# A message-passing kernel: ScalarE's queue fetches 16 of the gathered chunks row by row

## What was changed

In layer two 11 chunks (every 64th from 103) and in layer four 5 chunks (every 128th from 167) leave GpSimd's list. ScalarE's queue fetches them row by row, 8 rows to a block: four blocks per tile in layer two (one after the copy of line 485, three after the store), two per tile after the store in layer four. They land in two slots in the scratch buffer, which now lies right behind the ring in one tensor, so that a product can address either by an offset. The table of offsets has a row per layer (before: one for even and one for odd layers). At the start ScalarE loads three more small arrays of row indices, and VectorE scales them and writes 16 more table entries.

```diff
+OWN_EVERY = {1: 64, LAYERS: 128}
+OWN_FROM = {1: 103, LAYERS: 167}
+OWN_CHUNKS = {i: list(range(OWN_FROM[i], CHUNKS - 30, OWN_EVERY[i])) for i in (1, LAYERS)}
+OWN_BLOCKS = {1: 4, LAYERS: 2}
+OWN_SEMS = 4
...
+def by_rows(L):
+    return ROW_CHUNKS + OWN_CHUNKS.get(L, [])
...
-        poff = sb("poff", [R // 2 + 1, TILES * JP], I32)
+        poff = sb("poff", [32 * LAYERS + 1, TILES * JP], I32)
...
-        ring = sb("ring", [P, RPAD * W])
+        both = sb("both", [P, RPAD * W + 3840])
+        ring = both[:, 0:RPAD * W]
...
-        scr = sb("scr", [P, 3840])
+        scr = both[:, RPAD * W:RPAD * W + 3840]
...
+        own_at = [2320 + D * u for u in range(2)]
...
                     for c in range(R if L == 0 else 0, CHUNKS):
-                        if c in ROW_CHUNKS:
+                        if c in by_rows(L):
                             continue
...
+                for i in OWN_CHUNKS:
+                    e0 = (OWN_FROM[i] + 1 - OWN_EVERY[i]) * P
+                    if k == 0 or i == LAYERS:
+                        a.dma_start(sidx_own[i][:, k, :], of[e0:e0 + len(OWN_CHUNKS[i]) * OWN_EVERY[i] * P]
+                                    .rearrange("(m c e) -> m c e", c=OWN_EVERY[i], e=P)[:, OWN_EVERY[i] - 1, :])\
+                            .then_inc(s_sidx_in, 16)
...
+            def own_rows(L, t, u0, u1):
+                per = P // 8
+                nodes, table = (N, H[1]) if L < LAYERS else (2 * N, MSG)
+                flat = table.rearrange("(a n) d -> a (n d)", a=1).bitcast(U8)
+                for u in range(u0, u1):
+                    m, p0 = (t * OWN_BLOCKS[L] + u) // per, (t * OWN_BLOCKS[L] + u) % per * 8
+                    if m >= len(OWN_CHUNKS[L]):
+                        return
+                    if p0 == 0 and m >= 2:
+                        a.wait_ge(s_agg, L * TILES + last_reader(OWN_CHUNKS[L][m - 2]) + 1)
+                    _, rows = nc.values_load_multi_w_load_instructions(
+                        sidx_own[L][m:m + 1, L // LAYERS, p0:p0 + 8], engines=(mybir.EngineType.Activation,),
+                        min_val=0, max_val=(nodes - 1) * 4 * D,
+                        skip_runtime_bounds_check_because="the indices of the edges' sources")
+                    for e in range(8):
+                        a.dma_start(scr[p0 + e:p0 + e + 1, own_at[m % 2]:own_at[m % 2] + D].bitcast(U8),
+                                    flat[:, bass.ds(rows[e], 4 * D)]).then_inc(s_own[m % OWN_SEMS], 16)
...
                         act_turned(a, L, k, q)
+                        if L in OWN_CHUNKS and t == 0:
+                            all_stored(a, L)
+                        if L == 1:
+                            own_rows(L, t, 0, 1)
...
                             store_rows(a, H[L + 1], Hs[:, t * D:(t + 1) * D], t, stored(t))
+                            if L == 1:
+                                own_rows(L, t, 1, OWN_BLOCKS[1])
...
                             store_rows(a, out, ot[:, q, :], t, stored(t))
+                            own_rows(L, t, 0, OWN_BLOCKS[LAYERS])
...
             for m, c in enumerate(ROW_CHUNKS):
                 step(v.memset(slot_of[:, c:c + 1], row_slot(m) * W))
+            for i in OWN_CHUNKS:
+                for m, c in enumerate(OWN_CHUNKS[i]):
+                    step(v.memset(slot_of[32 * i:32 * i + 1, c:c + 1], RPAD * W + own_at[m % 2]))
...
+                            own_landed = len([r for r in OWN_CHUNKS.get(L, []) if r <= c])
+                            if own_landed > own_waited:
+                                pe.wait_ge(s_own[(own_landed - 1) % OWN_SEMS], own_count(L, own_landed - 1))
+                                own_waited = own_landed
-                            i = pe.matmul(ps[q][0:TN, 0:n], onehot[:, q, j, :], ring[:, bass.ds(offs[j], n)],
+                            i = pe.matmul(ps[q][0:TN, 0:n], onehot[:, q, j, :], both[:, bass.ds(offs[j], n)],
```

More of the change, by code:

```diff
@@ L48 @@
 SPREAD, SLACK = 0.05, 2.0
+assert not [c for i in (1, LAYERS) for c in OWN_CHUNKS[i] if c in ROW_CHUNKS]
 assert TN * TILES == N and FGROUPS * FG <= CP and FROW0 * W >= TILES * W and LASTE < P
@@ L92, in rows_sem, with gathered @@
     return (g + shift(L) // GRP) % (R // GRP) if g < MAIN else R // GRP + g - MAIN
-def gathered(cs):
-    return 16 * len([c for c in cs if c not in ROW_CHUNKS])
+def by_rows(L):
+    return ROW_CHUNKS + OWN_CHUNKS.get(L, [])
+def gathered(L, cs):
+    return 16 * len([c for c in cs if c not in by_rows(L)])
 def rows_count(L, c):
     mine = rows_sem(L, c)
-    return sum(gathered(cs) for i in range(L + 1) for g, cs in enumerate(GROUPS_OF)
+    return sum(gathered(i, cs) for i in range(L + 1) for g, cs in enumerate(GROUPS_OF)
                if rows_sem(i, cs[0]) == mine and (i, g) <= (L, GROUP_OF[c]))
@@ L110, in slot, with own_count @@
     return row_slot(ROW_CHUNKS.index(c)) if c in ROW_CHUNKS else (c + shift(L)) % R
+def own_count(L, m):
+    return sum(16 * P for i in OWN_CHUNKS for r in range(len(OWN_CHUNKS[i]))
+               if r % OWN_SEMS == m % OWN_SEMS and (i, r) <= (L, m))
 def row_count(L, m):
@@ L200, in gnn @@
         usc = sb("usc", [P, 2, 2, LU])
-        sidx = sb("sidx", [NRC, 2, P], I32)
+        sidx = sb("sidx", [64 + len(OWN_CHUNKS[LAYERS]), 2, P], I32)
+        sidx_sp = sidx[0:NRC, :, :]
+        sidx_own = {1: sidx[32:32 + len(OWN_CHUNKS[1]), :, :], LAYERS: sidx[64:64 + len(OWN_CHUNKS[LAYERS]), :, :]}
         lns = sb("lns", [TN, XB, 6])
         lnm = sb("lnm", [TN, XB, 3])
-        scr = sb("scr", [P, 3840])
+        scr = both[:, RPAD * W:RPAD * W + 3840]
         def cut(at, n):
@@ L221, in gnn @@
         late_src = cut(LG * HEADS * TN, 4 * LG * TN).rearrange("p (i c n) -> p i c n", i=4, n=TN)
-        edge_row = [cut(2300 + 40 * k, HEAD).bitcast(I32) for k in range(2)]
+        edge_row = [cut(2262 + HEAD * k, HEAD).bitcast(I32) for k in range(2)]
+        own_at = [2320 + D * u for u in range(2)]
         src_rel, is_late = cut(2400, HEAD), cut(2440, HEAD)
@@ L249, in gnn @@
         jrow = scr[0:1, 2 * CP + 1020:2 * CP + 1020 + 450]
-        slot_of = wrel[0:R // 2 + 1, :, :, :].rearrange("p r k n -> p (r k n)")[:, 0:CHUNKS].bitcast(I32)
+        slot_of = wrel[0:32 * LAYERS + 1, :, :, :].rearrange("p r k n -> p (r k n)")[:, 0:CHUNKS].bitcast(I32)
         assert 2 * CP + 1470 <= 3840 and TILES * BLOCKS == 350
@@ L309, in gnn @@
         s_row = [sem(f"s_row{u}") for u in range(ROW_SEMS)]
+        s_own = [sem(f"s_own{u}") for u in range(OWN_SEMS)]
         s_dv = sem("s_dv")
@@ L598, in _ @@
             general = flag_of(sp)
-            sp.wait_ge(s_sidx, 2)
+            sp.wait_ge(s_sidx, 4)
             with sp.If(general == 0):
@@ L611, in _ @@
                             _, rows = nc.values_load_multi_w_load_instructions(
-                                sidx[m:m + 1, L // LAYERS, p0:p0 + 16], engines=(mybir.EngineType.SP,),
+                                sidx_sp[m:m + 1, L // LAYERS, p0:p0 + 16], engines=(mybir.EngineType.SP,),
                                 min_val=0, max_val=(nodes - 1) * 4 * D,
@@ L737, in _ @@
                 e0 = (ROWS_FROM + 1 - ROWS_EVERY) * P
-                a.dma_start(sidx[:, k, :], of[e0:e0 + NRC * ROWS_EVERY * P]
+                a.dma_start(sidx_sp[:, k, :], of[e0:e0 + NRC * ROWS_EVERY * P]
                             .rearrange("(m c e) -> m c e", c=ROWS_EVERY, e=P)[:, ROWS_EVERY - 1, :])\
                     .then_inc(s_sidx_in, 16)
+                for i in OWN_CHUNKS:
[4 more added lines that the diff above has]
+                            .then_inc(s_sidx_in, 16)
             a.wait_ge(s_e_src, 48)
@@ L784, in units @@
                     unit_rows(u)
+            def own_rows(L, t, u0, u1):
[15 more added lines that the diff above has]
+                                    flat[:, bass.ds(rows[e], 4 * D)]).then_inc(s_own[m % OWN_SEMS], 16)
             general = flag_of(a)
+            a.wait_ge(s_sidx, 4)
             with a.If(general == 0):
@@ L962, in _ @@
             step(v.tensor_scalar(slot_of, slot_of, R - 1, None, ALU.bitwise_and))
-            v.wait_ge(s_sidx_in, 32)
-            step(v.scalar_tensor_tensor(sidx[:, 1, :], sidx[:, 0, :], 2.0, sidx[:, 1, :], ALU.mult, ALU.add))
+            v.wait_ge(s_sidx_in, 80)
+            for of in (sidx_sp, sidx_own[LAYERS]):
+                step(v.scalar_tensor_tensor(of[:, 1, :], of[:, 0, :], 2.0, of[:, 1, :], ALU.mult, ALU.add))
             own()
             step(v.tensor_scalar(slot_of, slot_of, float(W), None, ALU.mult))
-            for k in range(2):
-                v.tensor_scalar(sidx[:, k, :], sidx[:, k, :], float(4 * D), None, ALU.mult).then_inc(s_sidx, 1)
+            for of, k in ((sidx_sp, 0), (sidx_sp, 1), (sidx_own[1], 0), (sidx_own[LAYERS], 1)):
+                v.tensor_scalar(of[:, k, :], of[:, k, :], float(4 * D), None, ALU.mult).then_inc(s_sidx, 1)
             own()
@@ L1304, in _ @@
                     n = W if L == 0 else D
-                    waited = 0
```

(5 more changed lines are left out.)

## The program it belongs to

```python
h = relu(layernorm(x)); h[0] = mask_embed
for i in range(3):
    agg = segment_sum(h[src], dst, 6250) / deg
    z = batchnorm(agg @ Wl[i] + b[i] + h @ Wr[i])
    h = (relu(z) if i != 2 else z) + h
x = x + h
f = relu(layernorm(x))
msgs = edge_nn(f[src], W_rel[rel], b_rel[rel])       # computed per node and relation, then gathered
agg = segment_sum(msgs, dst, 6250)
x = x + mlp(lstm_gates(agg))
```

## Where the time went without the edit

| what | value |
|---|---|
| time, median of 3 runs | 3876.04 us (3874.64 to 3876.76) |
| time of the profiled execution | 3876.35 us |
| span of the profiled execution | 3874.5 us |
| TensorE (PE) busy | 3021.4 us, 78% |
| GpSimd (POOL) busy | 2900.0 us, 75% |
| VectorE (DVE) busy | 1369.8 us, 35% |
| ScalarE (ACT) busy | 888.5 us, 23% |
| chain that ended last | POOL 73%, issue 24%, PE 2%, DMA 1% |

### Profiler output for the unedited kernel

One profiled execution on the slowest core, in us unless ns is written; L12 is line 12 of the kernel. 1 busy time (PEld: TensorE's weight loads), 2 busy tenths in 40 slices (PEclk: granted clock), 3 DMA queues, 4 the chain that ended last, 5 costly groups with the idle time before them and its releaser, 6 DMA issues.

```text
span 3874.5 us, 60346 instructions
## 1 busy us (share of the span) xinstructions
PE 3021.4 (78%) x12911; PEld 2252.4 (58%) x12911; DVE 1369.8 (35%) x3866; ACT 888.5 (23%) x2117; POOL 2900.0 (75%) x3076
## 2 busy tenths in 40 slices
PE   4677676666877777777788889889988778788777
PEld 3455565555555555555556666666666556566665
DVE  7787777777211111111122222222222222222221
ACT  4665555555000000000011111111111111111111
POOL 6777777777777777777777777777777777777775
PEclk7888888888878888888899999999998998988898
DMA  7444444444434444343444444444443444343343
GB/s 195 115 116 115 115 115 115 117 114 115 127 115 115 115 115 115 114 115 115 118 121 129 128 129 128 129 128 130 128 127 114 115 115 115 114 115 115 115 115 93
DMA packets 217211, 464.60 MB, mean 120 GB/s; under 512 B 67150, under 2 KB 112168, under 8 KB 216854
## 3 DMA queue, kind: packets, MB, share of 16 engines
q0 software_dynamic: 146880, 401.28, 36.2%
q10 hardware_dynamic: 44032, 41.56, 3.6%
q1 hardware_dynamic: 25942, 17.85, 1.9%
HBM read 428.42 MB, written 32.00 MB: 119 GB/s over the span
## 4 chain that ended last, share of the span: by engine, by line
POOL 73%; issue 24%; PE 2%; DMA 1%; ACT 0%; DVE 0%; ACTq 0%; POOLq 0%; DVEq 0%
POOL ring L668 73%; PE ps L1330 1%; DMA ring<-h_dram,idx 0%; PE pC L444 0%; PE pD L453 0%; DMA ring<-msg_dram,idx 0%; PE pB L429 0%; PE pD L454 0%; PE pB L462 0%; DMA onehot<-in_dst_dram 0%; DMA ring<-in_x_dram,idx 0%; ACT scr L516 0%; DMA msg_dram<-scr 0%; PE pD L469 0%; PE pC L462 0%
## 5 line engine op out<-in xcount | busy, mean ns | idle before, releaser
L1330 PE MATMUL ps<-ring,onehot 128*125 x7200 | 2053.5, 427 | 524.9 <-DMA ring<-h_dram,idx 286.1
L1330 PEld LDWEIGHTS ps<-ring,onehot 128*125 128x125 f32 x7200 | 1390.4, 207 | 1016.9 <-issue 828.8
L668 POOL DMA_INDIRECT ring<-h_dram,idx x1472 | 1391.7, 945 | 448.7 <-issue 448.1
L668 POOL DMA_INDIRECT ring<-in_x_dram,idx x765 | 725.2, 948 | 242.3 <-issue 232.9
L668 POOL DMA_INDIRECT ring<-msg_dram,idx x736 | 698.2, 949 | 226.7 <-issue 223.7
L1004 DVE SCALAR_TENSOR_TENSOR onehot<-dstf,bound,pI 128x2250 f32<-128x2250 f32 x200 | 511.6, 2558 | 40.6 <-issue 40.6
L485 ACT COPY tT<-pA 128x500 f32<-128x500 f32 (+1 forms) x200 | 104.0, 520 | 1507.1 <-PE pA L422 1506.1
L774 ACT ACTIVATE ring<-ring,usc 128x256 f32<-128x256 f32 x782 | 401.9, 588 | 30.4 <-DVE usc L1043 30.3
L540 DVE TENSOR_SCALAR aggn<-ps,rdeg 125x256 f32<-125x256 f32 x150 | 72.6, 484 | 863.3 <-PE ps L1330 861.6
L1022 DVE BATCH_NORM_STATS2 ust<-ring 128x6 f32<-128x256 f32 x782 | 282.3, 413 | 162.2 <-DMA ring<-in_x_dram,idx 138.4
L422 PE MATMUL pA<-ident,aggn 125*128 125x125 f32 x400 | 94.2, 324 | 269.6 <-DVE aggn L540 268.9
(11 more groups left out here) (170 smaller groups left out, 2182.6 us busy)
## 6 DMA issues: line engine op xcount, KB each, us to landing
ring<-h_dram SPq DMA_DIRECT2D x4352, 1.0 KB
ring<-in_x_dram SPq DMA_DIRECT2D x2176, 1.0 KB
ring<-msg_dram SPq DMA_DIRECT2D x2176, 1.0 KB
ring<-h_dram,idx POOLq DMA_INDIRECT x1472, 2.8
ring<-in_x_dram,idx POOLq DMA_INDIRECT x765, 2.8
ring<-msg_dram,idx POOLq DMA_INDIRECT x736, 2.8
h_dram<-Hs ACTq DMA_DIRECT2D x100, 112.0 KB
msg_dram<-scr ACTq DMA_DIRECT2D x50, 224.0 KB
```

What stands on the lines that cost most here:

```text
L668: g.indirect_dma_start(ring[:, at:at + D], None, table, bass.IndirectOffsetOnAxis(idx[:, c:c + 1], 0))\
L1330: i = pe.matmul(ps[q][0:TN, 0:n], onehot[:, q, j, :], ring[:, bass.ds(offs[j], n)], start=(j == 0 and (L == 0 or t >= HEADS)), stop=(j == ...
```

## Timing with the edit

New time over old: 1.0159, so slower.

The changed kernel takes 3937.86 us (3933.12 to 3940.65) against 3876.13 us of the kernel before on the same chip: a ratio of 1.0159, 95% interval 1.0148 to 1.017. It is slower by 1.6%, where a gain of 0.5% was forecast. The profiled spans are 3934.3 and 3874.5 us, 59.8 us apart.

The account below looks back on a forecast made before the run. The prediction took GpSimd's issue of gathers to set the pace: 3876.0 us, less 20.0 for the gathers removed, plus 0.7 for index loads at the start, gives 3856.7 us, range 3853 to 3866.

Parts of the forecast that it names:

- the fit: ScalarE's queue in layer two: three row blocks after the store's issue, 9.7 us, fit the 12.7 us before the next copy.
- The price of a row: On ScalarE's queue: each row costs 0.404 us of issue, as on SyncE; four blocks of 8 take 12.9 us.
- TensorE's room: TensorE can follow faster gathers; in layer two alone it waited 189.3 us for gathered chunks.
- The price of a gather: On GpSimd: 1.250 us per chunk in layer two, 1.257 in layer four; 11 and 5 fewer save 20.0 us.
- The 0.7 us for the loads of indices at the start: Before the first gather: three added index loads, at most 0.45 us each, partly hidden, add 0.7 us.
- The strongest case against: ScalarE in layer two: at 0.6 us a row, tiles run 1.6 us over the gathers' pace, ending near 3940; slower: 0.06.

## Review

### Why the prediction was wrong

The forecast was 3856.7 us; the kernel took 3937.9, against 3876.1 before.

- **The main cause.** In layer four ScalarE issues 16 row DMAs per tile between the store of the tile's new rows and the copy of the next turned tile. In the trace that takes 7.5 to 8.1 us. In the kernel before, the gap between store and copy was 5.0 us on average, and 3.0 in a tile that waited for little. ScalarE works in order (the copy, whose tile had long been turned, started only behind the last row), and a tile of that layer is a closed round through it: copy, TensorE's products for the LSTM gates, activations, products of the small network, store, rows, next copy. The round became 21.6 us on average over the 40 tiles with rows, longer than the 19.1 us that a tile's gathers take, so ScalarE and not GpSimd set the pace of these tiles. By an estimate (below) most of the 2.5 us too much came through a lower clock of TensorE behind its wait for the copy. With one of the two blocks of rows moved behind the copy, where ScalarE waits for the gate products, the same 640 DMAs cost nothing that the interval shows: 0.9953 of the time before, against 1.0159 with both behind the store.
- **The step that failed** is the fit. The prediction worked out ScalarE's room for layer two (9.7 us of rows into a gap of 12.7) and wrote "They fit" for the whole change. Layer four, whose tile has nine more activations on ScalarE and a far smaller gap, was not looked at. The question would have been answered by the trace of before: of the 16.1 us of a tile of layer four that waited for little, 13.1 lie between the copy and the end of the store's issue, and with the forecast's own 0.404 us a row 13.1 + 16 x 0.404 = 19.6 is already over 19.1; with the 7.7 us that the rows really took it is 20.8.
- **The price of a row** was taken from SyncE, 0.404 us. On ScalarE, in blocks of 8, 16 rows took 7.67 us in one tile of layer four, 0.48 each, and 24 rows of layer two 11.4 us (1119.20 to 1130.57), 0.47 each. Each block carries its own load of indices, 0.83 us at the median, and SyncE's price is of blocks of 16. In layer two the rows hold up the copy as well, and TensorE waited 18.3 us for it there (before: 0.8), but the round of that tile is 17.7 us, under 19.1, and the layer's gain arrived in full.
- **TensorE's room.** The prediction said that TensorE has room to follow, and missed the clock. The wait for the copy leaves TensorE idle, and the gate products behind it run at a granted clock of 0.50 where they had 1.00. The 24 of a tile took 5.0 us on average and not 3.0. By an estimate from these rows, the round without that would be about 21.6 - 2.0 = 19.6 us, still over 19.1, so the fall of the clock makes up some 2.0 of the 2.5 us by which a round is too long, but needed the rows to begin it. Giving TensorE more sums to do ahead of its gate products did not help: the kernel took 1.0166 of the time before. No run took the clock away alone, and how much of the loss would then remain is open.
- **What was right.** The price of a gather, 1.250 us, and that it lies on the path: in the changed kernel's trace layer four begins 13.7 us earlier, where 13.75 were forecast for layer two's 11 gathers. With only these 11 chunks moved the time fell by 13.6 us (ratio 0.9965); with layer four's rows at 8 per tile for two chunks it fell by 16.3 us, as 13 gathers less should give. Each of these two is uncertain by some 5 to 7 us, so that they come so close is in part luck. The 0.7 us for the loads of indices at the start didn't come: the first gather began at 12.49 us, before at 12.82.
- **The strongest case against** was a row price of 0.6 us, by which layer two's tiles would take longer than their gathers. It gave 3940 us and came close to the measured time by luck, as this didn't happen: a row cost 0.47 to 0.48 us, layer two gained, and the loss was in layer four, for which the case had none.
- **The load on the DMA queues** isn't the cause. The Trainium skill, "Trainium Kernel Development and Optimization", section "Key Constraints", says that the queues of the issuing engines share the same 16 DMA engines, and that spreading the issue over engines saves only issue time. The runs agree: what was won is GpSimd's issue, 1.25 us for a chunk, and what was paid is ScalarE's; a gather took 945 ns before and after. From issue to landing a gather of layer four took 2.8 us before and 3.1 in the changed kernel, but 3.2 with one block moved, where nothing was lost.

### What to carry to other kernels

Work that is moved to an idle engine must fit into each stage's round on that engine, not into its busy share: ScalarE was busy 23% of the time, and the profile doesn't count the issue of DMAs as busy at all. Add the new work to the stretch from one tile's first instruction to the next on the engine that gets it, and compare the sum with the pace of what binds now, for every layer that is touched. Where it doesn't fit, put it in pieces where the engine waits for another one within the round; the same 16 rows per tile cost about 2 us per tile in one place (79.8 us over 40 tiles) and nothing that the interval shows when half of them stood in another.

### What the runs showed of the hardware

- 128 rows of 1 KB by ScalarE's queue, with offsets in registers, cost it about 60 us of issue (0.47 to 0.48 us per row in blocks of 8), against 1.25 us of GpSimd for one indirect gather of as many rows. In layer two, where ScalarE's round had the time, it gained 13.7 us; in layer four, where it had not, 73.5 us were lost.
- TensorE's granted clock was 0.50 in the gate products (3228 to 3233 us) behind an idle stretch of some 5 us, and 1.00 in the stretch behind them (3234 to 3241 us). Over 500 us of layer four a gate product took 0.206 us on average, where it had taken 0.125 in the kernel before.
